# Attention block and low-rank linear layer on one core: two key and query tiles loaded ahead of the hand-over, and the output projection given a bank and a place of its own

## Chip, cores and metric

One Trainium2 chip, one core. The metric is the device time of the kernel in microseconds (us). The engines are TensorE (PE, with its weight loads as PEld), VectorE (DVE), ScalarE (ACT), GpSimd (POOL) and SyncE (SP), which here issues every DMA.

## What is computed

Input x is 4 x 2048 tokens of width 256, in float32. Cut to what matters:

```python
def attn(h):                                   # 16 heads of 16, one shared key and value head
    q = (h @ Wq.T).reshape(b, t, 16, 16)
    k, v = h @ Wk.T, h @ Wv.T
    logits = einsum('btnh,bsh->bnts', q, k) / 4
    logits = where(abs(i - j) <= 64, logits, -1e30)   # local window of 64 to either side
    return einsum('bnts,bsh->btnh', softmax(logits), v).reshape(b, t, 256) @ Wf.T + bf
x = x + attn(layernorm(x))
x = x + layernorm(x) @ (W + up_aux @ lora_up @ lora_down @ down_aux).T + b
```

## The kernel before

**Two phases.** Phase 1 runs over 16 tiles of 512 tokens (`p1(s, u)`, s is the tile): normalise, transpose, project to queries, keys and values, split queries and keys into three bf16 parts, and store all of it to scratch in DRAM (`q_scratch`, `k_scratch`, `v_scratch`; SP lines 291, 295, 300). SP loads x four tiles ahead (`load_x(s + 4)`, line 264). Phase 2 runs over 64 blocks of 128 tokens (`p2(n, u)`), four blocks to a tile. Every engine has its own instruction list written out in order, and only semaphores tie the lists together. `between` joins the phases: the last two or three steps of phase 1 are interleaved with the first steps of phase 2, with `hand_over` waits.

**A step of phase 2** works on several blocks at once: scores of block n, the key-major scores and exponentials of block c = n-2, the product with v and the output projection of block b = n-3, and the second norm and linear layer of block e = n-4. The names used later:
- `s(j)`, line 491, j = 0..5: scores in query-major order, for the row maximum. VectorE reduces each with `mx_(j)` (line 777). GpSimd splits the maxima in `mp` (lines 867 to 873), TensorE transposes them (571), ScalarE copies them to `mt` (674), and SP sends them into the operand `qs` (359) for the block's `st`.
- `st(j)`, lines 510 and 516, j = 0..4: scores in key-major order. ScalarE exponentiates them with `ex(j)` (653 and 656, tile `pr` for the last).
- `times_v` and `times_rest` (527, 535): the product with v, into `pvbank`. VectorE transposes it to `ot` (784), takes the reciprocal of the sum (789) and writes the normalised `on` (792).
- TensorE transposes `on` (586), ScalarE copies it to `onT` (685), TensorE multiplies by Wf (594) into `dbank`, and VectorE adds the residual: `x2` (805).
- TensorE transposes `x2` (562), ScalarE copies `x2T` (669), TensorE applies the linear layer (576) into the same `dbank`, ScalarE scales it to `yl` (680), and GpSimd adds to `ob` (900).

In one TensorE step the order is: waits for the query operand of block n (`s_qs`) and the key operand (`s_kc`), `times_v`, `times_rest`, s(0), transposes of x2, s(1), st(0), st(1), transpose of mp, linear layer, s(2), st(2), st(3), transposes of on, s(3), s(4), projection by Wf, s(5), st(4).

**Loading for phase 2.** A tile's queries come by `q_load` in six DMAs (line 317), its keys by `k_load` in seven (329 and 331). GpSimd's `keys` (853, 855) and ScalarE's copy (691; VectorE's 816 for block 0) lay them out per block. Before the change tile 0 is loaded in SP's steps 10 to 13, its keys last, and tile 1 partly in steps 14 and 15 and partly after the loop, its keys behind two waits for stored values.

## Time and profile before

| | us |
|---|---|
| three runs, median (lowest to highest) | 565.43 (564.45 to 566.16) |
| profiled execution, its own time | 566.99 |
| its span, first to last instruction | 565.1 |
| mean granted TensorE clock of the span | 0.974 of full |
| instructions in the span | 16742 |
| DMA moved in the span | 81.09 MB |

The span is what the trace covers; the rest of the time lies around it. The trace has phase 1 up to about 100 us, the hand-over to about 137 us, 60 regular steps of phase 2 to about 540 us, and a drain of 25 us. Starts and durations in the timeline are microseconds from the span's start; a bracket behind a row is the idle time of that engine just before it and who ended it.

### The profile page before, as it was taken

The numbers are of one execution on the slowest core, as the hardware profiler recorded it, in microseconds if no ns is written. First come the engines' busy times: TensorE is split into PE (matmuls) and PEld (weight loads), VectorE is DVE, ScalarE is ACT, GpSimd is POOL, SyncE is SP. The second block draws the span as 40 slices with busy tenths as digits, with TensorE's granted clock in tenths as the row PEclk, the third lists the DMA queues.
The fourth block names the chain that finished last, engine by engine and source line by source line (L and its number), as shares of the span: only waits on it lengthen the run. The fifth ranks groups of instructions, "written<-read, shape, count | busy, mean of one in ns | idle before, by whom it ended". The sixth has DMA issues, their size and how long they took to land.

```text
span 565.1 us, 16742 instructions
## 1 busy us (share of the span) xinstructions
PE 521.1 (92%) x4700; PEld 334.3 (59%) x4700; DVE 421.4 (75%) x1116; ACT 359.4 (64%) x786; POOL 389.3 (69%) x852
## 2 busy tenths in 40 slices
PE   3999999339999999999999999999999999999995
PEld 2455555125666666666666666666666666666663
DVE  6888896436777777778787777877887877777852
ACT  1566777215766766666677767666676777766762
POOL 1567777424777777777777777777777777777763
PEclk9999999758999999999999999999999999999999
DMA  7499988684645665755555565655656566572211
GB/s 227 165 256 296 286 266 282 202 180 78 130 99 129 135 141 107 151 120 122 127 114 131 112 133 111 140 134 110 142 125 136 120 122 145 126 147 62 61 32 38
DMA packets 144898, 81.09 MB, mean 143 GB/s; under 512 B 101818, under 2 KB 130272, under 8 KB 144864
## 3 DMA queue, kind: packets, MB, share of 16 engines
q1 hardware_dynamic: 144864, 80.69, 59.9%
q8 instruction: 16, 0.26, 0.2%
q14 instruction: 18, 0.15, 0.1%
HBM read 56.12 MB, written 23.76 MB: 141 GB/s over the span
## 4 chain that ended last, share of the span: by engine, by line
PE 63%; issue 11%; ACT 9%; SPq 6%; POOL 6%; DMA 2%; DVE 2%; ACTq 0%; POOLq 0%; DVEq 0%
PE qbank L594 12%; PE pvbank L527 10%; PE bank L491 8%; PE qbank L576 7%; PE pvbank L535 7%; PE bank L510 6%; PE bank L516 4%; ACT onT L685 4%; PE qbank L421 3%; SPq L329 3%; POOL qp L840 2%; PE qbank L562 2%; ACT pm L653 2%; POOL rs L831 2%; DMA qs<-mt 1%
## 5 line engine op out<-in xcount | busy, mean ns | idle before, releaser
L777 DVE TENSOR_REDUCE mx<-bank 128x3 f32<-128x432 f32 (+1 forms) x384 | 199.6, 547 | 49.8 <-PE bank L491 49.4
L653 ACT ACTIVATE pm<-bank 128x512 f32<-128x512 f32 x256 | 153.6, 601 | 20.8 <-PE bank L510 15.2
L491 PE MATMUL bank<-kg,qs 113*128 113x144 bf16 x1024 | 122.0, 231 | 9.8 <-POOL ke L855 6.5
L491 PEld LDWEIGHTS bank<-kg,qs 113*128 113x128 bf16 x1024 | 79.8, 99 | 48.4 <-issue 29.0
L669 ACT COPY x2T<-qbank 128x256 f32<-128x256 f32 x64 | 23.9, 373 | 111.9 <-PE qbank L562 111.9
L510 PE MATMUL bank<-qs,kg 116*128 116x256 bf16 x512 | 78.3, 274 | 8.9 <-DMA qs<-mt 8.5
L784 DVE STREAM_TRANSPOSE ot<-pvbank 128x512 f32<-128x512 f32 x64 | 45.9, 717 | 46.1 <-PE pvbank L535 46.1
L594 PE MATMUL qbank<-wf,onT 128*128 128x256 f32 x256 | 72.4, 405 | 7.6 <-ACT onT L685 1.9
L867 POOL TENSOR_TENSOR mp<-mx,zero 128x16 bf16<-128x16 f32 x64 | 14.2, 222 | 90.9 <-DVE mx L777 90.9
L527 PE MATMUL pvbank<-pm,vm 128*32 128x256 f32 x1024 | 69.3, 389 | 1.4 <-issue 1.4
L576 PE MATMUL qbank<-wcen,x2T 128*128 128x256 f32 x256 | 69.3, 393 | 0.9 <-ACT x2T L669 0.9
L691 ACT COPY qs<-qin 96x1024 f32<-96x1024 f32 x63 | 65.9, 1046 | 0.0
L421 PE MATMUL qbank<-xnT,wq 128*128 128x512 f32 x128 | 63.5, 621 | 0.0
L853 POOL COPY kg<-kt 97x576 f32<-97x576 f32 x64 | 53.0, 829 | 6.3 <-DMA kt<-in_edge_row 6.3
L594 PEld LDWEIGHTS qbank<-wf,onT 128*128 128x128 f32 x256 | 43.3, 189 | 23.1 <-ACT onT L685 19.8
L510 PEld LDWEIGHTS bank<-qs,kg 116*128 116x128 bf16 x512 | 44.3, 97 | 15.1 <-DMA qs<-mt 8.4
L900 POOL TENSOR_TENSOR ob<-yl,x2b 128x256 f32<-128x256 f32 x64 | 46.2, 722 | 6.6 <-ACT yl L680 6.6
L885 POOL TENSOR_TENSOR xr<-xr,bf_bc 128x256 f32<-128x256 f32 x64 | 46.8, 732 | 4.3 <-DMA xr<-in_x 4.3
L877 POOL TENSOR_TENSOR x2b<-x,b_bc 128x256 f32<-128x256 f32 x64 | 46.5, 727 | 4.7 <-DVE x L805 4.5
L576 PEld LDWEIGHTS qbank<-wcen,x2T 128*128 128x128 f32 x256 | 43.5, 190 | 5.0 <-ACT x2T L669 1.7
L840 POOL TENSOR_TENSOR qp<-qr,qp 128x512 bf16<-128x512 f32 x32 | 36.8, 1161 | 13.2 <-ACT qp L634 12.7
L535 PE MATMUL pvbank<-pr,vbd 64*128 64x256 f32 x256 | 45.5, 432 | 0.0
(76 smaller groups left out, 799.8 us busy)
## 6 DMA issues: line engine op xcount, KB each, us to landing
qin<-q_scratch SPq DMA_DIRECT2D x96, 256.0 KB, 4.0
q_scratch<-qp SPq DMA_DIRECT2D x16, 768.0 KB
vm<-v_scratch SPq DMA_DIRECT2D x64, 144.0 KB, 3.5
xt<-in_x SPq DMA_DIRECT2D x16, 512.0 KB, 4.9
xr<-in_x SPq DMA_DIRECT2D x32, 256.0 KB, 4.1
out_y<-ob SPq DMA_DIRECT2D x32, 256.0 KB, 2.6
kt<-k_scratch SPq DMA_DIRECT2D x96, 24.0 KB
k_scratch<-kp SPq DMA_DIRECT2D x16, 96.0 KB
```

Source lines behind the costliest of these rows:

```text
L421: mm = pe.matmul(qbank[:, h], wq[:, c, h * P:(h + 1) * P], xnT[:, par, c], start=(c == 0), stop=(c == FC - 1))
L491: mm = pe.matmul(tile[:, (i - first) * GWIN:(i - first + 1) * GWIN], qs[0:KMASK, u % RING, g, 8 * hp:8 * hp + 8].rearrange("k h q -> k (h ...
L510: mm = pe.matmul(tile[:, i * 256:(i + 1) * 256], kg[0:KALL, sl, 2 * j + i, 0:P // 2].bitcast(BF16), queries(2 * j + i), start=(i == 0), st ...
L527: pe.matmul(pvbank[k * VW:(k + 1) * VW, a, 0:256], vm[:, u % RING, g], pm[:, u % 2, g], start=True, stop=False, skip_group_check=True)
L535: pe.matmul(pvbank[:, a, 0:256], vbd[rows, u % 2].rearrange("p g c -> p (g c)"), pr[rows, u % 2], start=False, stop=True, skip_group_check ...
L576: mm = pe.matmul(dbank[:, 0:WIDTH], x2T[:, k], wcen[:, k], start=(k == 0), stop=(k == FC - 1))
L594: mm = pe.matmul(dbank[:, 0:WIDTH], onT[:, k], wf[:, k], start=(k == 0), stop=(k == FC - 1))
L653: act.activation(pm[:, par, 2 * j:2 * j + 2].rearrange("p g c -> p (g c)"), tile[:, :], ACT.Exp, scale=SCALE).then_inc(s_ex, 1)
L691: act.copy(qs[0:KROWS, ua % RING], q_rows(ua % BPT, ua // BPT % 2)).then_inc(s_qs, 1)
L777: dve.tensor_reduce(mx[:, u % 2, first:past], sbank[j % 2][:, 0:(past - first) * GWIN].rearrange("p (k c) -> p k c", c=GWIN), AX.X, ALU.ma ...
L840: pool.tensor_tensor(qp[:, u, 2, h], qr[:, h], qp[:, u, 1, h], ALU.subtract).then_inc(s_q3, 1)
L853: pool.tensor_copy(kg[0:KEDGE, sl % RING], bass.AP(kt, sl // BPT % 2 * (KT // 2) + at, [[2 * KT // 2, KEDGE], [GQ // 2, GROUPS], [1, GWIN ...
```

## The change

Two edits. SP loads key tile 0 in step 7, query tile 0 in steps 8 to 10, query tile 1 in steps 11 to 13 and key tile 1 in step 14, and the stored values are waited for ahead of `loads(0, 0)`. In phase 2 the attention output is normalised directly after its transpose on VectorE, its TensorE transposes stand directly behind the linear layer's matmuls, the projection writes to the free half of the first bank of `pvbank` and stands between s(3) and s(4), and x2 is added between mx_(3) and mx_(4). ScalarE copies onT ahead of yl, and lays out the queries after ex(4). The product with v stands ahead of TensorE's waits for the next block's operands, and gains a wait for x2 of the block before it, since both use the bank.

```diff
+        wfbank = pvbank[:, 0, 256:512]
@@ SP
             def first_tiles(s):
-                if s == 10:
+                if s == 7:
                     sp.wait_ge(s_halo, 16 * 4)
                     for i in range(3):
                         sp.wait_ge(s_stq[i], 16 * S_DMAS)
-                if s in (10, 11):
-                    q_load(0, 0, s - 10, s - 9)
-                elif s in (12, 13):
-                    q_load(0, 0, 2 * (s - 11), 2 * (s - 10))
-                elif s in (14, 15):
-                    q_load(1, 1, 2 * (s - 14), 2 * (s - 13))
-                if s == 13:
                     k_load(0, 0)
+                elif 8 <= s < 11:
+                    q_load(0, 0, 2 * (s - 8), 2 * (s - 7))
+                elif 11 <= s < 14:
+                    q_load(1, 1, 2 * (s - 11), 2 * (s - 10))
+                elif s == 14:
+                    k_load(1, 1)
...
-            loads(0, 0)
-            q_load(1, 1, 4, Q_DMAS)
             for i in range(2):
                 sp.wait_ge(s_stv[i], 16)
-            k_load(1, 1)
+            loads(0, 0)
             loads(1, 1)
@@ PE, times_v
                     wait(pe, s_ot, n)
+                    if a == 0:
+                        wait(pe, s_x2, n)
                     wait(pe, s_ex, STU * n + 2 * (a + 1))
@@ PE, p2
                     if there(c, BLOCKS):
                         scores_t(c, uc, j)
 
+                if there(b, BLOCKS):
+                    times_v(b, ub)
+                    times_rest(b, ub)
                 if there(n, BLOCKS):
                     wait(pe, s_qs, n + 1)
                     wait(pe, s_kc, n + 1)
-                if there(b, BLOCKS):
-                    times_v(b, ub)
-                    times_rest(b, ub)
                 s(0)
                 if there(e, BLOCKS):
                     wait(pe, s_x2, e + 1)
@@ PE, p2
                                  idb[:]).then_inc(s_mtp, 1)
                 if there(e, BLOCKS):
                     wait(pe, s_x2T, e + 1)
+                    wait(pe, s_yl, e)
                     for k in range(FC):
                         mm = pe.matmul(dbank[:, 0:WIDTH], x2T[:, k], wcen[:, k], start=(k == 0), stop=(k == FC - 1))
                     mm.then_inc(s_ffn, 1)
-                s(2)
-                st(2)
-                st(3)
                 if there(b, BLOCKS):
                     wait(pe, s_on, b + 1)
                     wait(pe, s_mt, seen(b + 3))
@@ PE, p2
                     for k in range(FC):
                         mm = pe.transpose(trbank[:, k * P:(k + 1) * P], on[:, k], idf[:])
                     mm.then_inc(s_ntp, 1)
+                s(2)
+                st(2)
+                st(3)
                 s(3)
-                s(4)
                 if there(b, BLOCKS):
                     wait(pe, s_onT, b + 1)
-                    wait(pe, s_yl, b)
+                    wait(pe, s_x2, b)
                     for k in range(FC):
-                        mm = pe.matmul(dbank[:, 0:WIDTH], onT[:, k], wf[:, k], start=(k == 0), stop=(k == FC - 1))
+                        mm = pe.matmul(wfbank, onT[:, k], wf[:, k], start=(k == 0),
+                                       stop=(k == FC - 1))
                     mm.then_inc(s_wf, 1)
+                s(4)
                 s(5)
                 st(4)
 
@@ ACT, p2
                     wait(act, s_m[(u - 3) % RING], 16 * ((m - 2) // RING + 1))
                     act.copy(mt[:, (u - 1) % 2], trbank[0:PARTS * UNITS, 0:P // 2].bitcast(BF16)).then_inc(s_mt, 1)
                 ex(1)
+                if there(b, BLOCKS):
+                    wait(act, s_ntp, b + 1)
+                    wait(act, s_wf, b)
+                    act.copy(onT[:].rearrange("p h (g q) -> p g h q", q=GQ),
+                             trbank[:, 0:WIDTH].rearrange("p (g h q) -> p g h q", h=2, q=GQ)).then_inc(s_onT, 1)
                 if there(e, BLOCKS):
                     wait(act, s_ffn, e + 1)
                     wait(act, s_rs2, e + 1)
                     wait(act, s_ob, e - 1)
                     act.mul(yl[:, u % 2], dbank[:, 0:WIDTH], rs2[:, u % 2:u % 2 + 1]).then_inc(s_yl, 1)
                 ex(2)
-                if there(b, BLOCKS):
-                    wait(act, s_ntp, b + 1)
-                    wait(act, s_wf, b)
-                    act.copy(onT[:].rearrange("p h (g q) -> p g h q", q=GQ),
-                             trbank[:, 0:WIDTH].rearrange("p (g h q) -> p g h q", h=2, q=GQ)).then_inc(s_onT, 1)
                 ex(3)
+                ex(4)
                 if there(a, BLOCKS):
                     wait(act, s_qin, 16 * Q_DMAS * (a // BPT + 1))
                     wait(act, s_stp, STU * (a - 3))
                     act.copy(qs[0:KROWS, ua % RING], q_rows(ua % BPT, ua // BPT % 2)).then_inc(s_qs, 1)
-                ex(4)
 
             def hand_over(n):
                 if n == 0:
@@ DVE, p2
                     wait(dve, s_pv, 2 * (b + 1))
                     wait(dve, s_on, b)
                     dve.transpose(ot[:].rearrange("p a h c -> p (a h c)"), pvbank[:, :, 0:256]).then_inc(s_ot, 1)
-                mx_(0)
-                mx_(1)
                 if there(b, BLOCKS):
                     wait(dve, s_ot, b + 1)
                     dve.reciprocal(rden[:], ot[:, :, :, HD]).then_inc(s_rd, 1)
@@ DVE, p2
                                       ot[:, :, :, 0:HD].rearrange("p a h d -> p (a h) d"),
                                       rden[:].rearrange("p a h -> p (a h)").unsqueeze(2).to_broadcast([P, HEADS, HD]),
                                       ALU.mult).then_inc(s_on, 1)
+                mx_(0)
+                mx_(1)
                 mx_(2)
                 mx_(3)
-                mx_(4)
-                mx_(5)
                 if there(b, BLOCKS):
                     wait(dve, s_wf, b + 1)
                     wait(dve, s_xb, b + 1)
                     wait(dve, s_xtp, b - 1)
                     wait(dve, s_x2b, b - 1)
-                    dve.tensor_tensor(x2[:, pb], dbank[:, 0:WIDTH], xr[:, (u - 3) % XRING], ALU.add).then_inc(s_x2, 1)
+                    dve.tensor_tensor(x2[:, pb], wfbank, xr[:, (u - 3) % XRING], ALU.add).then_inc(s_x2, 1)
+                mx_(4)
+                mx_(5)
+                if there(b, BLOCKS):
                     wait(dve, s_x2, b + 1)
                     dve.bn_stats(st2[:], x2[:, pb]).then_inc(s_st2, 1)
                     wait(dve, s_st2, b + 1)
```

## Rows read from the trace of the kernel before

**Rows 1.** Page, part 1: busy time, share of the span, instructions.

```profile
PE 521.1 (92%) x4700; PEld 334.3 (59%) x4700; DVE 421.4 (75%) x1116; ACT 359.4 (64%) x786; POOL 389.3 (69%) x852
```

**Rows 2.** Windows: busy by engine, granted clock, DMA share, GB/s.

```profile
73.98:79.30 5.32, 5.32 (x34) 2.78 (x33) 4.84 (x18) 3.74 (x11) 4.15 (x5) 1.00 0.92 296
79.30:84.64 5.34, 5.34 (x34) 2.78 (x33) 4.87 (x19) 3.76 (x11) 4.15 (x5) 1.00 0.86 275
...
128.00:131.00 3.00, 2.66 (x28) 0.88 (x25) 1.25 (x3) 1.48 (x3) 1.43 (x5) 0.50 0.32 50
...
301.07:307.71 6.64, 6.54 (x67) 4.43 (x66) 5.26 (x13) 4.60 (x10) 5.04 (x13) 1.00 0.75 164
```

**Rows 3.** Timeline of SP's queue: start, duration, line, tile.

```profile
64.23 1.21 SPq L300 DMA_DIRECT2D v_scratch<-vn  x1
66.16 0.38 SPq L264 DMA_DIRECT2D xt<-in_x  x1
...
100.00 3.80 SPq L329 DMA_DIRECT2D kt<-k_scratch  x6
...
104.33 0.36 SPq L291 DMA_DIRECT2D q_scratch<-qp  x1
...
105.40 1.23 SPq L300 DMA_DIRECT2D v_scratch<-vn  x1
...
122.46 0.86 SPq L359 DMA_DIRECT2D qs<-mt  x1
```

**Rows 4.** Timeline, all engines, 97 to 125 us.

```profile
97.46 2.27 POOL L840 TENSOR_TENSOR qp<-qr,qp 128x512 bf16<-128x512 f32 x2 [0.90 <-ACT qp L634]
...
106.64 0.24 POOL L855 COPY ke<-kt 97x64 f32<-97x64 f32 x1
...
124.93 1.03 PE L510 MATMUL bank<-qs,kg 116*128 116x256 bf16 x4 [8.10 <-DMA qs<-mt]
```

**Rows 5.** VectorE's timeline at tile 12, and tile xt.

```profile
71.98 1.39 DVE L719 BATCH_NORM_STATS2 st<-xt 128x6 f32<-128x256 f32 x4
```

```profile
DMA to landing us min/median/max: 3.6/4.9/6.1
```

**Rows 6.** Timeline of one regular step of phase 2, all engines.

```profile
306.08 1.07 PE L527 MATMUL pvbank<-pm,vm 128*32 128x256 f32 x16
...
307.71 0.36 PE L491 MATMUL bank<-kg,qs 113*128 113x144 bf16 x3
307.85 0.72 DVE L784 STREAM_TRANSPOSE ot<-pvbank 128x512 f32<-128x512 f32 x1 [0.64 <-PE pvbank L535]
...
309.50 0.23 DVE L789 RECIPROCAL rden<-ot 128x16 f32<-128x16 f32 x1
...
309.77 0.48 DVE L792 TENSOR_TENSOR on<-ot,rden 128x256 f32<-128x256 f32 x1
309.77 0.35 PE L491 MATMUL bank<-kg,qs 113*128 113x144 bf16 x3
...
309.96 0.60 PE L510 MATMUL bank<-qs,kg 116*128 116x256 bf16 x4
...
311.30 0.73 PEld L594 LDWEIGHTS qbank<-wf,onT 128*128 128x128 f32 x4 [0.29 <-ACT onT L685]
...
311.62 1.05 ACT L691 COPY qs<-qin 96x1024 f32<-96x1024 f32 x1
...
312.72 0.59 PEld L527 LDWEIGHTS pvbank<-pm,vm 128*32 128x32 f32 x16 [0.18 <-ACT qs L691]
...
312.88 0.38 ACT L656 ACTIVATE pr<-bank 128x256 f32<-128x256 f32 x1 [0.21 <-PE bank L516]
```

**Rows 7.** Timeline of the drain, last block.

```profile
557.52 1.13 PE L594 MATMUL qbank<-wf,onT 128*128 128x256 f32 x4 [0.61 <-ACT onT L685]
558.69 0.42 DVE L805 TENSOR_TENSOR x<-qbank,xr 128x256 f32<-128x256 f32 x1 [2.42 <-PE qbank L594]
...
559.17 0.44 PE L562 MATMUL qbank<-idf,x 128*128 128x128 f32 x2 [0.52 <-DVE x L805]
```

## The prediction

> **What bounds the kernel now.** I read the page first: TensorE is busy for 92% of the span and no other engine for more than 75% [rows 1], so what counts is where TensorE stops, and for whom. The windows then split the span. Phase 1 is full on TensorE in each step of 5.33 us, with DMA at 0.86 to 0.92 of its time [rows 2]. The timeline of the hand-over shows two holes. First the scores of block 0 wait for key tile 0: SP issues `k_load(0, 0)` last, at 100.00, and GpSimd is ready with it at 106.64 + 0.24 = 106.88 [rows 3, 4], though its own work for step 14 ended at 97.46 + 2.27 = 99.73. Then TensorE stands for 8.10 us, until 124.93, for the maxima of block 0 (`qs<-mt`), which SP issues only at 122.46, because query and key loads of tile 1 lie ahead of it in the queue [rows 3, 4]. The clock is at half speed still at 128 to 131 us [rows 2].
>
> Third, a regular step. From `times_v` at 306.08 to the next at 312.72 are 6.64 us; there are 60 such steps. The weight-load queue is idle 0.29 us for onT ahead of the projection and 0.18 us for the query copy ahead of `times_v` [rows 6]. Everything else in that step is TensorE's own work. VectorE (5.25 of 6.64 us) and GpSimd (5.04) have room [rows 2], so their order matters and their sum does not.
>
> **Edit 2, the regular step.** Count from the start of `times_v`. It starts the same, and its result is transposed on VectorE from 307.85, that is 1.77, to 2.49. Reciprocal and `on` now follow at once. From the start of the one to the end of the other is 309.77 + 0.48 - 309.50 = 0.75, with a hand-off of 0.04: `on` is ready at 3.28. TensorE reaches the place directly behind the linear layer at 309.77, that is 3.69 [rows 6]. So the transposes of `on` wait for nothing. ScalarE's copy is then hidden behind s(2), st(2), st(3) and s(3), and the 0.29 us stall goes.
>
> TensorE needs from `times_v` to the projection 311.30 - 306.08 = 5.22 now. Off go 0.29 of stall and s(4), three matmuls: 309.96 - 309.77 = 0.19 for a group of three [rows 6]. That leaves 4.74. Now the added wait: `times_v` needs x2. In the drain, projection start to x2 start is 558.69 - 557.52 = 1.17, x2 takes 0.42, and TensorE starts 0.06 behind its end [rows 7]: 1.65. The new cycle is 4.74 + 1.65 = **6.39 us**. What TensorE has to do meanwhile, s(4), s(5) and st(4), is shorter: without any wait the step would be 6.64 - 0.29 - 0.18 = 6.17. So x2 is late by about 0.2 us, the whole of TensorE's queue (`times_v`, `times_rest`, s(0)) stands behind it, and x2 ends the cycle in place of onT and the query copy. I take 6.39, since each link is a row: 60 x 0.25 = **15 us** saved. Bounds: 0.47 x 60 = 28 if the wait is free, and nothing if some other link restores 6.64.
>
> What is late next? The exponential `pr` starts 0.16 into the step and takes 0.38; the moved query copy of 1.05 us then ends at 1.59, and s(0), now the first to need it, comes at 307.71, that is 1.63 [rows 6]. That is just hidden. mx_(0), now behind `on`, has from 3.28 until s(2), which follows the transposes: thin too. VectorE adds x2 ahead of mx_(4) and mx_(5), so the maxima of a block end about 0.6 us later and GpSimd's chain with them. It is idle for 6.64 - 5.04 = 1.6 us of a step [rows 2], which covers it. onT ahead of yl costs yl one copy, behind which only the output store waits. `wait s_yl` ahead of the linear layer asks for a yl of the block before, done since most of a step: nothing. In the drain both gains and the x2 wait meet, so I count zero there.
>
> **Edit 1, the hand-over.** Nothing on GpSimd waits for a load any more. Its step 14 ends at 99.73, and SP follows: the stores of q and k (104.33 to 105.40, 1.07 us), the store of v (1.27 with its gap) bring it to 102.1. `k_load(1, 1)` costs what `k_load(0, 0)` cost, 104.33 - 100.00 = 4.33: 106.4 [rows 3]. Its wait for `s_kc` is for the first `keys`, which GpSimd has ready by 100.8. Behind it lie the three stores of step 15 (2.3: 108.7), the load of xr and one of vm (about 1.1), and one more store (1.0). The maxima of block 0 go out at about 110.9 instead of 122.46: **11.5 us** earlier. They exist by then, since the scores start about 6 us earlier. All else is shifted with that transfer.
>
> The price is in phase 1. `k_load(0, 0)` stands in SP's queue from 64.23 + 1.21 = 65.44 for 4.33 us, ahead of the load of x for tile 12, which goes at 66.16 now and will at 69.8. That load needs 4.9 us to land (3.6 at best), so 74.7, and VectorE wants the tile at 71.98 [rows 3, 5]: a stall of 2.7 us (1.4 at best). TensorE has no slack there [rows 2], so all of it is lost. Then steps 8 to 10 each move two query copies of 256 KB beside everything else, 0.52 MB; at the 296 GB/s of the fullest step that is 1.8 us each, 5.3 us in all. The window with one such copy moved no more per second (275) than the one without [rows 2], so I don't take DMA to have room. The 2.7 us stall and 0.9 us of slack (71.98 - 66.16 - 4.9) absorb 3.6 of it. I take a loss of 2.7 + 1.7 = **4.4 us**; bounds 1.4 and 8.0.
>
> The Trainium skill, DMA: Bandwidth & Descriptors, HWDGE ordering under Queues, rings and completion order, says that each engine consumes its descriptors in ring order, which would put the x tiles behind the query copies as I have it; no row above shows the order. The same page's Specifications give about 358 GB/s from HBM to a core. By that, a step of 1.48 + 0.52 = 2.0 MB takes 5.6 us instead of 5.33, an estimated 0.8 us over three steps, and the loss would be 2.7. The trace's fullest step has 296, so I stay with the rows.
>
> The clock: four key-major matmuls took 1.03 us at half clock and 0.60 at full [rows 4, 6]. If it stayed high, the 6 us of work from 124.93 to 131 would shrink by up to 2.5 us. TensorE is still lightly used in the shorter hand-over, so this is between 0 and 2.5; I take 1.
>
> **Sum.** 15 + 11.5 - 4.4 + 1 = 23 us, from the profiled execution's own 566.99 (span 565.1 and 1.9 around it) to 544. The median of the runs is 1.6 below the profiled one: 565.4 - 23 = **542 us**.
>
> **Rivals.**
> - Both edits pay, as above, with 537 to 547 as its own range: 0.54.
> - The step stays near 6.64: the wait for x2, the query copy (0.04 us of cover) or the transfer of the maxima behind seven key issues takes the stall over. For it: those links and `on` (3.28 for 3.69) have under 0.5 us of cover. Against it: each comes out hidden. Only 8 us stay: 557. Chance 0.13.
> - Phase 1 gives the hand-over back: every x tile from 12 on is late, loss 8 or more. For it: DMA at 0.92 [rows 2]. Against it: only four x tiles are left to load by then. 547 to 551: 0.13.
> - The x2 wait is nearly free and phase 1 loses 2 us: step 6.2, 28 + 11.5 - 2: 528 to 534. For it: the duration of a matmul's end is a model, so the 1.17 may hold some cover. 0.09.
> - Slower than before: the x2 loop overruns. It holds the head of TensorE's queue, so a late onT or `on` comes back a full turn later. The hand-over nets 8.1, which is 0.135 us a step: it decides from a step of 6.78, that is if the loop through x2 is 0.39 longer than I count, for instance with onT 0.5 us late. A step of 6.95 gives 576. Against it: ScalarE has 1.3 us a step free. 0.07.
> - The remaining 0.04 is no change.
>
> **Range.** 533 to 555: it takes in the first case, the phase 1 case and half of the two beside them. A difference under 0.3% (1.7 us) can't be told from none. Faster 0.89, same 0.04, slower 0.07.
>
> **What would show it.** The step: `times_v` to `times_v` at 6.39; an idle time of TensorE ahead of line 527 released by VectorE's x2, of about 0.2; none ahead of 594; 586 directly behind 576 without a wait on `on`; s(0) not waiting for line 691. The hand-over: first scores at about 101 us plus the loss of phase 1, `qs<-mt` issued near 111 plus the loss. Phase 1: VectorE's line 719 waits for xt by 2 to 4 us at tile 12, and less at 13 to 15. I am wrong if x tiles keep coming late, if the clock falls for longer than before, or if line 510 waits for `qs<-mt` in every fourth block: a step shorter by 0.25 leaves less time for it, while the 4.33 us of key issues ahead of it stay as long.

## The result, and the profile after

The changed kernel takes 560.09 us (four runs, 558.64 to 562.26) against 565.46 us (four runs, 564.45 to 566.16) before: a ratio of 0.990, 95% interval 0.988 to 0.993. It is faster by 5.4 us, where 23 were forecast, and 560.09 lies outside the range of 533 to 555. The profiled execution took 562.26 us, the longest of the four, its span 560.4, mean granted clock 0.970, so the two spans compared below differ by 4.7 us.

Page, part 1, of the changed kernel. TensorE is still the engine that is full, at 93%; the next, VectorE, is at 76%.

```profile
PE 518.9 (93%) x4700; PEld 348.1 (62%) x4700; DVE 423.8 (76%) x1116; ACT 360.7 (64%) x786; POOL 380.0 (68%) x852
```

Timeline of one regular step of the changed kernel, to be laid beside [rows 6].

```profile
302.23 1.07 PE L528 MATMUL pvbank<-pm,vm 128*32 128x256 f32 x16
...
304.01 0.72 DVE L787 STREAM_TRANSPOSE ot<-pvbank 128x512 f32<-128x512 f32 x1 [0.74 <-PE pvbank L536]
...
305.05 0.42 DVE L793 TENSOR_TENSOR on<-ot,rden 128x256 f32<-128x256 f32 x1
...
306.02 0.38 PE L585 MATMUL qbank<-idf,on 128*128 128x128 f32 x2
...
306.44 0.37 ACT L682 COPY onT<-qbank 128x256 f32<-128x256 f32 x1 [0.23 <-PE qbank L585]
...
307.00 0.73 PEld L595 LDWEIGHTS pvbank<-wf,onT 128*128 128x128 f32 x4
...
307.06 1.07 PE L595 MATMUL pvbank<-wf,onT 128*128 128x256 f32 x4
...
308.18 0.42 DVE L806 TENSOR_TENSOR x<-pvbank,xr 128x256 f32<-128x256 f32 x1 [0.31 <-PE pvbank L595]
...
308.82 0.62 PEld L528 LDWEIGHTS pvbank<-pm,vm 128*32 128x32 f32 x16 [0.38 <-issue]
308.85 1.07 PE L528 MATMUL pvbank<-pm,vm 128*32 128x256 f32 x16
```

The reader is to see two things. The stall for onT ahead of the projection is gone, as forecast. And the queue of weight loads is now idle for 0.38 us ahead of the product with v, which starts 0.25 us after x2 has ended (308.18 + 0.42 = 308.60, then 308.85). The step is 308.85 - 302.23 = 6.62 us, where it was 6.64. Idle time that is given as "issue" here is still a wait: its releaser is told by the rows around it, not by the bracket.

The timeline of TensorE again: the first, the second and the last product with v of the changed kernel.

```profile
127.65 1.92 PE L528 MATMUL pvbank<-pm,vm 128*32 128x256 f32 x16
...
135.54 1.07 PE L528 MATMUL pvbank<-pm,vm 128*32 128x256 f32 x16
...
547.61 1.07 PE L528 MATMUL pvbank<-pm,vm 128*32 128x256 f32 x16 [0.42 <-DVE x L806]
```

Before, these stood at 129.22, 137.09 and 553.06. From the second to the last, 62 steps, are 547.61 - 135.54 = 412.1 us, where there were 416.0: 3.9 us less. The second starts 1.6 us earlier. Both together are the 5.5 us by which the last one is earlier. The span is only 4.7 us shorter: the end of the kernel takes 0.7 us longer (560.4 - 547.61 = 12.8 us, where it was 565.1 - 553.06 = 12.0), as the last linear layer takes 1.97 us, at a granted clock of 0.63 (554 to 556.5 us), where it took 1.13 at 1.00.

Phase 1 and the hand-over of the changed kernel, SP's queue, for [rows 3]:

```profile
65.21 4.90 SPq L330 DMA_DIRECT2D kt<-k_scratch  x6
70.57 0.28 SPq L332 DMA_DIRECT2D kt<-in_edge_row  x1
70.90 0.38 SPq L265 DMA_DIRECT2D xt<-in_x  x1
...
110.43 4.04 SPq L330 DMA_DIRECT2D kt<-k_scratch  x6
...
118.46 2.36 SPq L301 DMA_DIRECT2D v_scratch<-vn  x1
120.93 0.86 SPq L360 DMA_DIRECT2D qs<-mt  x1
```

VectorE at the x tiles 12, 13 and 15, for [rows 5] (tile 14 waited 0.64):

```profile
74.92 1.40 DVE L722 BATCH_NORM_STATS2 st<-xt 128x6 f32<-128x256 f32 x4 [3.33 <-DMA xt<-in_x]
...
82.48 1.41 DVE L722 BATCH_NORM_STATS2 st<-xt 128x6 f32<-128x256 f32 x4 [2.15 <-DMA xt<-in_x]
...
95.38 1.41 DVE L722 BATCH_NORM_STATS2 st<-xt 128x6 f32<-128x256 f32 x4 [1.42 <-DMA xt<-in_x]
```

TensorE in the hand-over, for [rows 4]: the last group of query projections of phase 1 (at 96.85 before), the first scores (at 107.03 before) and the first key-major scores (at 124.93 before).

```profile
104.28 3.70 PE L419 MATMUL qbank<-xnT,wq 128*128 128x512 f32 x8
...
108.54 0.54 PE L489 MATMUL bank<-kg,qs 113*128 113x144 bf16 x6 [0.55 <-POOL ke L859]
...
123.36 1.03 PE L508 MATMUL bank<-qs,kg 116*128 116x256 bf16 x4 [5.01 <-DMA qs<-mt]
```

Phase 1 ends 7.4 us later, and the first scores, which lost their wait of 6.47 us for key tile 0, are 1.5 us later than before all the same. The maxima leave at 120.93 instead of 122.46, and TensorE has them 1.6 us earlier.

Windows of both kernels over the last part of phase 1, and of the changed kernel in the hand-over (stretch, its length, busy time of PE, PEld, DVE, ACT and POOL, granted clock, DMA share, GB/s); first before, then after:

```profile
60.00:80.00 20.00, 19.94 (x115) 10.31 (x113) 18.42 (x66) 14.46 (x35) 15.65 (x19) 1.00 0.88 270
80.00:100.00 20.00, 20.00 (x125) 10.29 (x124) 13.56 (x44) 14.12 (x34) 14.96 (x19) 1.00 0.84 271
```

```profile
60.00:80.00 20.00, 16.57 (x99) 8.61 (x98) 15.16 (x53) 11.53 (x28) 12.63 (x16) 0.92 0.70 208
80.00:100.00 20.00, 18.26 (x101) 9.27 (x100) 14.38 (x51) 11.17 (x27) 12.28 (x15) 0.91 1.03 325
...
120.00:130.00 10.00, 6.24 (x45) 3.51 (x47) 1.95 (x4) 3.79 (x7) 3.92 (x11) 0.50 0.48 100
```

From 80 to 100 us TensorE was busy all the time before, and for 18.26 of 20 us after, at a granted clock of 0.91. DMA moved 325 GB/s there, so the transfers were not simply queued at 296 GB/s. But its engines were full, at a share of 1.03, after a stretch of 0.70 in which the key issues held SP. x tiles 13 to 15, issued at 75.86, 81.26 and 87.33, are used 6.6, 7.3 and 8.0 us later, where 4.9 us was the median before.

### The profile page after: what moved, and what is told of

It reads as the page before. It is cut to its first block, busy times and chain, and to the rows that moved or that the text cites. A ratio compares the mean times of both kernels' runs of the same rounds, so it can differ in the third digit from the quotient of the medians.

```text
span 560.4 us, 16862 instructions
## 1 busy us (share of the span) xinstructions
PE 518.9 (93%) x4700; PEld 348.1 (62%) x4700; DVE 423.8 (76%) x1116; ACT 360.7 (64%) x786; POOL 380.0 (68%) x852
## 4 chain that ended last, share of the span: by engine, by line
PE 79%; issue 7%; POOL 4%; DVE 3%; DMA 3%; SPq 2%; ACT 1%; POOLq 0%; DVEq 0%
PE pvbank L528 12%; PE bank L489 12%; PE qbank L578 11%; PE pvbank L595 11%; PE bank L508 10%; PE pvbank L536 7%; PE qbank L419 3%; PE bank L514 3%; PE qbank L563 3%; PE qbank L585 3%; DMA xt<-in_x 2%; POOL qp L844 2%; POOL rs L835 1%; PE qbank L572 1%; PE bank L442 1%
## 5 line engine op out<-in xcount | busy, mean ns | idle before, releaser
L656 ACT ACTIVATE pm<-bank 128x512 f32<-128x512 f32 x256 | 145.8, 600 | 16.3 <-PE bank L508 10.5
L489 PE MATMUL bank<-kg,qs 113*128 113x144 bf16 x1024 | 119.7, 230 | 4.0 <-DVE mx L780 3.5
L489 PEld LDWEIGHTS bank<-kg,qs 113*128 113x128 bf16 x1024 | 82.7, 99 | 39.6 <-issue 22.5
L578 PE MATMUL qbank<-wcen,x2T 128*128 128x256 f32 x256 | 71.5, 402 | 1.0 <-ACT x2T L672 0.9
L595 PE MATMUL pvbank<-wf,onT 128*128 128x256 f32 x256 | 69.0, 392 | 0.5 <-ACT onT L682 0.5
L528 PEld LDWEIGHTS pvbank<-pm,vm 128*32 128x32 f32 x1024 | 31.8, 110 | 34.1 <-issue 26.3
L659 ACT ACTIVATE pr<-bank 128x256 f32<-128x256 f32 x64 | 24.6, 385 | 38.8 <-PE bank L514 38.8
L806 DVE TENSOR_TENSOR x<-pvbank,xr 128x256 f32<-128x256 f32 x64 | 27.2, 425 | 26.5 <-PE pvbank L595 26.5
L595 PEld LDWEIGHTS pvbank<-wf,onT 128*128 128x128 f32 x256 | 43.5, 190 | 4.6 <-ACT onT L682 1.3
```

The lines of the kernel that those rows point to most:

```text
L489: mm = pe.matmul(tile[:, (i - first) * GWIN:(i - first + 1) * GWIN], qs[0:KMASK, u % RING, g, 8 * hp:8 * hp + 8].rearrange("k h q -> k (h ...
L528: pe.matmul(pvbank[k * VW:(k + 1) * VW, a, 0:256], vm[:, u % RING, g], pm[:, u % 2, g], start=True, stop=False, skip_group_check=True)
L578: mm = pe.matmul(dbank[:, 0:WIDTH], x2T[:, k], wcen[:, k], start=(k == 0), stop=(k == FC - 1))
L595: mm = pe.matmul(wfbank, onT[:, k], wf[:, k], start=(k == 0), stop=(k == FC - 1))
L656: act.activation(pm[:, par, 2 * j:2 * j + 2].rearrange("p g c -> p (g c)"), tile[:, :], ACT.Exp, scale=SCALE).then_inc(s_ex, 1)
```

## The experiments

e1 to e12 were timed beside the kernel before, whose median was between 565.75 and 565.90 us then; beside the changed kernel it was 565.46. A row stands for 4 to 6 executions, that of e1 for 12. The last two columns come from the timeline: the start of the last query projections of phase 1, and the time from the second to the last product with v (62 steps). Both are of the one profiled execution: kernels with the same loads in phase 1 (changed, e1, e3, e4, e5 and e12) end it between 103.03 and 104.44, and e9 and e11, also alike there, differ by 2.2 us, so smaller differences in that column show nothing.

| kernel | us, median (lowest to highest) | ratio to before, 95% | end of phase 1 | 62 steps |
|---|---|---|---|---|
| before | | | 96.85 | 416.0 |
| changed | 560.09 (558.64 to 562.26) | 0.988 to 0.993 | 104.28 | 412.1 |
| e1, loads alone | 565.32 (562.64 to 567.71) | 0.996 to 1.000 | 104.44 | 415.5 |
| e2, order alone | 563.23 (562.21 to 563.60) | 0.993 to 0.997 | 96.94 | 412.0 |
| e3, half 1 of the product first | 546.53 (544.64 to 548.83) | 0.964 to 0.969 | 103.03 | 398.4 |
| e4, wait for x2 last | 557.22 (556.04 to 559.00) | 0.982 to 0.987 | 103.91 | 407.6 |
| e5, e3 with the keys split | 542.73 (541.60 to 544.57) | 0.958 to 0.962 | 103.19 | 394.4 |
| e6, query copies behind the x tiles | 561.64 (559.32 to 562.32) | 0.990 to 0.994 | 100.49 | 412.7 |
| e7, late loads | 562.57 (561.41 to 564.47) | 0.993 to 0.997 | 96.41 | 412.6 |
| e8, keys of tile 1 behind the maxima | 559.61 (558.20 to 563.29) | 0.987 to 0.993 | 103.77 | 412.4 |
| e9, e5 with spread loads | 537.14 (535.86 to 538.26) | 0.946 to 0.951 | 98.18 | 394.5 |
| e10, changed with spread loads | 554.17 (552.77 to 559.67) | 0.976 to 0.980 | 101.56 | 412.7 |
| e11, e9 with a store moved | 534.90 (534.78 to 535.70) | 0.943 to 0.947 | 100.39 | 394.2 |
| e12, changed with that store moved | 561.69 (560.22 to 563.63) | 0.990 to 0.995 | 103.88 | 412.8 |

**Each edit alone.** e1 is the kernel before with SP's part of the diff, and e2 the changed kernel with SP's part taken back.

> Only the edit to SyncE's loads, on the kernel before. Theory A (each edit moved little by itself: the loads took 7.4 us out of phase 1 by late x tiles and gave about 9 back at the hand-over; the new order took 0.02 us off a step): 563 to 565, VectorE waiting for xt by 7 to 8 us in all at tiles 12 to 15, steps of 6.64 us. Rival B (the new order hides a gain of the loads, or the loads would be better without it): 558 to 561, the time of the whole change. Rival C (the loads lose by themselves): 567 or more.

> Only the new order of phase 2, on the kernel before, SyncE's loads as before. Theory A: steps of 6.62 instead of 6.64 us, hand-over as before with its 8 us stall, 563 to 565. Rival B (the order makes all of the gain): 559 to 561, which needs steps of 6.55. Rival C (the order loses): above 566.

The loads alone bring 0.6 us and the order alone 2.7. The traces say the same: in e1 the 62 steps are as before, the end of phase 1 and the start of the key-major scores as in the changed kernel (123.19 us). In e2 it is the reverse: the 62 steps are those of the changed kernel, and the hand-over has its old wait, 8.15 us to 124.93. So each edit is responsible for its own stretch, and each gave little. The two gains are 3.3 us together, where both edits at once bring 5.4; the traces can't place the rest, since the profiled execution of e2 was its fastest, at 562.21 us, and that of the changed kernel its slowest, at 562.26.

**The wait for x2.** The product with v writes half 0 of `pvbank` first, which is the bank that also holds the projection of the block before. e3 writes half 1 first, so the wait for x2 stands in front of the second eight matmuls, not at the head of the queue. e4 leaves the halves as they are and puts the wait for x2 behind the wait for the exponentials.

```diff
--- e3
-                for a in range(2):
+                for a in (1, 0):
                     wait(pe, s_ot, n)
                     if a == 0:
                         wait(pe, s_x2, n)
-                    wait(pe, s_ex, STU * n + 2 * (a + 1))
+                    wait(pe, s_ex, STU * n + 4)
--- e4
                     wait(pe, s_ot, n)
+                    wait(pe, s_ex, STU * n + 2 * (a + 1))
                     if a == 0:
                         wait(pe, s_x2, n)
-                    wait(pe, s_ex, STU * n + 2 * (a + 1))
```

> The changed kernel, with the two halves of the product with v in the other order: first the half in the second bank, whose place nobody shares, then the half in the bank where x2 is read. The wait for x2 is kept, but eight matmuls stand ahead of it. Theory X (the late x2 at the head of TensorE's queue sets the step, with about 0.3 us from its end to the first weight load): step 6.35 to 6.40, 60 x 0.25 = 15 us less, 543 to 547. Rival Y (TensorE's own matmuls and its sequencer fill the step, x2 comes along in time by chance): step stays 6.60 to 6.62, 559 to 561. Rival Z (the halves need the fourth exponential first and wait for it instead): 6.6 with an idle time released by line 656.

> The changed kernel, with the wait for x2 put behind the wait for the exponentials, as the last one ahead of the first matmul with v. Theory X2 (part of the missing 0.19 us is the sequencer: waits that stand by themselves, 51 ns each and about 0.1 apart, come after the one for x2): step 6.50 to 6.55, time 4 to 7 us less, 553 to 556. Rival Y2 (the order of waits doesn't matter, the delay is the signal of VectorE to TensorE or the matmuls in front): 6.62, 559 to 561.

e3, timeline. The next product with v starts at 294.97, while x2 is still under way (294.60 + 0.42 = 295.02), and the following one at 301.31, 6.34 us later.

```profile
294.60 0.42 DVE L806 TENSOR_TENSOR x<-pvbank,xr 128x256 f32<-128x256 f32 x1 [0.30 <-PE pvbank L595]
...
294.86 0.66 PEld L528 LDWEIGHTS pvbank<-pm,vm 128*32 128x32 f32 x16
...
294.97 1.04 PE L528 MATMUL pvbank<-pm,vm 128*32 128x256 f32 x16
```

That is 13.6 us for two lines, and 13.7 us of it are in the 62 steps (412.1 to 398.4). The place of this one wait was worth about what I had forecast for the whole edit of phase 2.

e4, timeline, and then the stand-alone waits on TensorE's sequencer between the end of x2 and the weight load, first of the changed kernel (from 308.6 us), then of e4 (from 301.2 us): count, and minimum, median and maximum in ns.

```profile
300.80 0.42 DVE L806 TENSOR_TENSOR x<-pvbank,xr 128x256 f32<-128x256 f32 x1 [0.30 <-PE pvbank L595]
...
301.34 0.62 PEld L528 LDWEIGHTS pvbank<-pm,vm 128*32 128x32 f32 x16 [0.28 <-issue]
301.37 1.07 PE L528 MATMUL pvbank<-pm,vm 128*32 128x256 f32 x16
```

```profile
L68 PEldq EVENT_SEMAPHORE  x2: 51/51/51, 308.6 to 308.7; - x2
```

```profile
L68 PEldq EVENT_SEMAPHORE  x1: 51/51/51, 301.3 to 301.3; - x1
```

One wait fewer behind the late one: the weight load follows x2 by 301.34 - 301.22 = 0.12 us instead of 308.82 - 308.60 = 0.22, and the step is 6.51 us instead of 6.62. The wait behind, for exponentials that were already there, still cost 0.1 us. The 62 steps are 4.5 us shorter, where 0.11 in each would be 6.8, and the time, 557.22, lies slightly above what was expected of it: 14 of the 62 steps take 6.67 us or more, and two of these wait for `qs<-mt` (0.17 and 0.85 us).

**The transfer of the maxima inside the loop.** In e3 the list of waits counts 11 waits of line 508 for `qs<-mt`, 8.2 us in all, where the changed kernel has the one of the hand-over. The other ten are of 0.15 to 0.88 us and stand four or eight steps apart (26 or 52 us), in the step where SP has seven key issues ahead of that transfer. e5 issues four in one step and three in the next.

```diff
...
                 if u % BPT == 1 and later:
-                    k_load(t, par)
+                    k_load(t, par, 0, 4)
+                if u % BPT == 2 and later:
+                    k_load(t, par, 4)
```

> The variant with the second half first, and SyncE's seven key loads of a tile issued four in one block step and three in the next instead of all at once. Theory M (with x2 out of the way, the transfer of the maxima, issued behind two query and seven key loads, is late in about one step of four and costs the 0.2 us by which those steps exceed 6.35): line 508 no longer waits for qs<-mt in the regular steps, 2 to 4 us less, 542 to 545. Rival N (the longer steps come from elsewhere, code loading at the loop's end or DMA traffic itself): no change, 545 to 548.

The list of waits, of e3 and then of e5: total, times, longest.

```profile
PE bank L508 <- DMA qs<-mt: 8.2, 11, 5.0
```

```profile
PE bank L513 <- DMA qs<-mt: 5.4, 1, 5.4
```

The ten waits are gone and the 62 steps are 4.0 us shorter (398.4 to 394.4); the time is 3.8 us less. So the last "I am wrong if" of the prediction is real for a step near 6.35. At 6.62 us it costs hardly anything: no such wait stands in the loop of the changed kernel, and a single one of 0.5 to 0.7 us in those of e6, e7, e10 and e12.

**Phase 1 and the hand-over.** Three kernels each move some of the loads that stood in the way of the changed kernel. The lines that e7 and e8 take out are partly left out here.

```diff
--- e6: queries of tile 0 in steps 11 to 13, of tile 1 in 14, keys of tile 1 in 15
-                elif 8 <= s < 11:
-                    q_load(0, 0, 2 * (s - 8), 2 * (s - 7))
                 elif 11 <= s < 14:
-                    q_load(1, 1, 2 * (s - 11), 2 * (s - 10))
+                    q_load(0, 0, 2 * (s - 11), 2 * (s - 10))
                 elif s == 14:
+                    q_load(1, 1, 0, Q_DMAS)
+                elif s == 15:
                     k_load(1, 1)
--- e7: keys of tile 0 in step 11, its queries in 12 and 13, all of tile 1 behind the first maxima
+                elif s == 11:
                     k_load(0, 0)
+                elif 12 <= s < 14:
+                    q_load(0, 0, 3 * (s - 12), 3 * (s - 11))
...
             step(2, 2)
+            q_load(1, 1, 0, Q_DMAS)
+            k_load(1, 1)
--- e8: only the keys of tile 1 behind the first maxima
-                elif s == 14:
-                    k_load(1, 1)
...
             step(2, 2)
+            k_load(1, 1)
```

> The changed kernel, key tile 0 still loaded in step 7, but every query load and key tile 1 only from step 11 on, when the last x tile has been issued. Theory P (two separate prices in phase 1: 3.3 us for the key issues ahead of the x load of tile 12, and about 4.2 us for query copies ahead of x tiles 13 to 15): VectorE waits for xt by 3 to 3.5 us at tile 12 and by under 0.5 at the others, first scores at about 104 us, and 557 to 559. Rival Q (one price: once tile 12 is late, the others are late too, whatever is queued): waits of 1 to 2 us at tiles 13 to 15 remain, first scores at 108, 560 to 562.

> The changed kernel with no load for phase 2 before step 11 (key tile 0 in step 11, query tile 0 in steps 12 and 13), and tile 1's queries and keys behind the first transfer of maxima. Theory P: VectorE waits for xt as little as before the change (about 2 us in the whole span), first scores at 102 to 105, the first qs<-mt issued at 112 to 114 instead of 120.9, and 551 to 555, if the second transfer of maxima, now behind 13 loads, costs no more than 3 us. Rival R (the clock or DMA traffic in the hand-over sets its length, not the order in SyncE's queue): 558 to 561.

> The changed kernel with one thing moved: key tile 1 loaded behind the first transfer of maxima instead of in step 14. Theory S (the seven issues ahead of qs<-mt are what TensorE waits for): qs<-mt issued 4 us earlier, line 508 starting at about 119 instead of 123.4, 555 to 557. Rival T (the second transfer of maxima, behind the seven issues now, is late by as much): 559 to 561.

e6, timelines of VectorE and TensorE:

```profile
74.29 1.41 DVE L722 BATCH_NORM_STATS2 st<-xt 128x6 f32<-128x256 f32 x4 [2.38 <-DMA xt<-in_x]
...
106.76 0.69 DVE L820 COPY qs<-qin 96x1024 f32<-96x1024 f32 x1 [5.54 <-DMA qin<-q_scratch]
...
107.71 0.54 PE L489 MATMUL bank<-kg,qs 113*128 113x144 bf16 x6 [3.52 <-DVE qs L820]
```

With no query copy ahead of them, x tiles 13 to 15 are not late any more, and tile 12, behind the seven key issues, still is: phase 1 ends 3.8 us earlier than in the changed kernel. Then the first scores wait for the queries, and the gain is gone. The Trainium skill, DMA: Bandwidth & Descriptors, HWDGE ordering, says that each DMA engine consumes its descriptors in ring order; that x tiles are late behind query copies and on time ahead of them agrees with it. The count of late tiles, 4 against 1, does not separate this order from plain traffic, for in e6 the DMA share from 80 to 100 us is 0.82 and not 1.03.

e7, timeline of TensorE. Nothing of phase 1 is lost, the first key-major scores start 5.2 us earlier than in the changed kernel, and the second block's then wait for loads that now lie ahead of its own maxima.

```profile
118.21 1.03 PE L507 MATMUL bank<-qs,kg 116*128 116x256 bf16 x4 [2.31 <-DMA qs<-mt]
...
129.81 1.03 PE L507 MATMUL bank<-qs,kg 116*128 116x256 bf16 x4 [3.75 <-DMA qs<-mt]
```

e8, SP's timeline. The keys of tile 1 held SP for 4.5 us ahead of the maxima; without them the maxima leave only 2.3 us earlier. For 2.2 us SP now stands idle (109.73 to 111.96), until the stores of step 15 have their data, and the store of v that is left ahead takes 3.17 us instead of 2.36.

```profile
115.36 3.17 SPq L301 DMA_DIRECT2D v_scratch<-vn  x1
118.64 0.84 SPq L360 DMA_DIRECT2D qs<-mt  x1
```

All three end within 2.5 us of the changed kernel and above what was expected of them (557 to 559, 551 to 555, 555 to 557), and e6 and e8 can't be told from it. In e8 the second transfer of the maxima, now behind the keys, leaves at 125.63 where it left at 124.82, later by less than its rival asks; the time is the rival's all the same.

**Loads spread out.** e9 (on e5) and e10 (on the changed kernel) issue the same 26 loads one to four at a time over steps 5 to 14, between the load of x and the stores of a step. Shown are the added lines of SP's steps; `k_load` takes a first and a last DMA as in e5.

```diff
+                if isinstance(s, int) and s >= 5 and s < TILES:
+                    first_tiles(s)
...
+                if 5 <= s < 8:
+                    k_load(0, 0, (0, 3, 6)[s - 5], (3, 6, K_DMAS)[s - 5])
+                if 6 <= s < 12:
+                    q_load(0, 0, s - 6, s - 5)
+                if s == 9:
+                    sp.wait_ge(s_k, 16 * K_DMAS)
+                if 9 <= s < 12:
+                    k_load(1, 1, (0, 3, 6)[s - 9], (3, 6, K_DMAS)[s - 9])
+                if 12 <= s < 15:
+                    q_load(1, 1, 2 * (s - 12), 2 * (s - 11))
```

> The same spread loads on the variant with the second half first and the later key loads split (542.7 us). Theory P2: 532 to 535. Rival R2: 538 or more.

> The changed kernel with the same early loads, but spread and put behind the x load of their step instead of ahead of the next one: keys of tile 0 three, three and one in steps 5 to 7, keys of tile 1 so in steps 9 to 11, queries of tile 0 one a step in steps 6 to 11, queries of tile 1 two a step in steps 12 to 14. Theory P2 (the hand-over's gain was eaten by late x tiles, and by the seven key issues ahead of the maxima; neither is needed): VectorE waits for xt by under 3 us in all, first scores at 101 to 102 instead of 108.5, qs<-mt issued at 109 to 111 instead of 120.9, 549 to 552. Rival R2 (phase 1 has no DMA time for 1.8 MB more, wherever the issues stand): x tiles late by 4 us or more in all, first scores at 105 or later, 555 or more.

Both gain, 5.6 and 5.9 us, with the 62 steps unchanged: 394.5 and 412.7. Phase 1 ends 2.7 us earlier in e10 than in the changed kernel, and the first maxima leave 4.4 us earlier (116.50). The spread did not bring all x tiles in time: VectorE waits 4.7 us in all for tiles 10 to 15 in e10 (7.5 for 12 to 15 in the changed kernel), and its first scores come at 105.81, which are the signs that the rival R2 named, while the times of both kernels lie between theory and rival, 2 us above the theory. The trace of e10 is of its slowest execution (559.67 us at a mean granted clock of 0.973); the other five took 552.77 to 556.21 at 0.980 to 0.987. e9, timeline of SP:

```profile
109.79 3.40 SPq L303 DMA_DIRECT2D v_scratch<-vn  x1
113.30 0.83 SPq L367 DMA_DIRECT2D qs<-mt  x1
```

**The store ahead of the maxima.** In e9 the maxima are ready at 109.21, and the last store of v holds SP for 3.4 us. e11 and e12 move it behind their transfer, in e9 and in the changed kernel.

```diff
-            p1(TILES, 0)
             sp.wait_ge(s_mask, 16 * len(masks))
             step(2, 2)
+            p1(TILES, 0)
```

> The spread loads with half 1 first and the keys split (537.14 us), and SP's last store of values moved from ahead of the first transfer of the maxima to behind it. In that kernel the maxima of block 0 are copied by 109.21 us, the store holds SP from 109.79 to 113.19, and the transfer goes out at 113.30; TensorE stands 3.48 us for it. Theory V (the store is only in the way, and what it costs is its place in the queue): the transfer goes out at about 109.8, the key-major scores of block 0 start at about 112.3 with hardly a wait, and most of the 3.4 us arrives at the end, as 5.6 of 6.7 did between the two kernels before: 534.0 to 535.0 us. Rival V2 (the slow thing is the traffic on the DMA queues, which fills them whichever DMA is issued): the issue of the maxima itself now takes 3 us or lands late, TensorE still waits over 2.5 us, and the time stays within 1 us of 537.1.

> The changed kernel with that one store moved behind the first transfer of the maxima, and nothing else. There the maxima are copied by 115.37, the store holds SP from 118.46 to 120.82, and the transfer goes out at 120.93; the query maxima could not leave before 118.46, as the key loads of tile 1, three stores and two loads are ahead. Theory V: the transfer goes out at about 118.5, TensorE's wait falls from 5.01 to about 2.6 us, and the time is 2 to 2.4 us below the changed kernel's: 557.5 to 558.5 us. Rival V2: no gain, 559.5 to 561 us.

SP's queue of e12, and what TensorE has of it:

```profile
118.33 2.10 SPq L360 DMA_DIRECT2D qs<-mt  x1
...
122.93 1.03 PE L508 MATMUL bank<-qs,kg 116*128 116x256 bf16 x4 [5.31 <-DMA qs<-mt]
```

The maxima leave 2.6 us earlier than in the changed kernel, but their issue now takes 2.10 us instead of 0.86, and from issue to TensorE are 4.60 us instead of 2.43. TensorE gains 0.4 us. No gain of the kernel is to be seen (561.69). This is what the rival V2 had, that the DMA which comes next is slow there, whichever it is; that the traffic in the queues is the reason wasn't tried by itself. In e11 the issue is 1.65 us and the key-major scores start 1.0 us later than in e9 (116.63 against 115.67), in an execution whose phase 1 ended 2.2 us later with the same loads. Counted from there they come 1.2 us sooner (16.2 against 17.5 us), so theory V may have a part of the 2.2 us by which the time is less. The larger part of the difference between the two traces is in the products with v. First e9, timeline and window, then e11:

```profile
119.96 1.92 PE L537 MATMUL pvbank<-pm,vm 128*32 128x256 f32 x16
...
129.51 1.04 PE L537 MATMUL pvbank<-pm,vm 128*32 128x256 f32 x16
```

```profile
120.00:130.00 10.00, 9.56 (x75) 6.08 (x71) 4.50 (x11) 4.32 (x9) 2.75 (x8) 0.56 0.25 58
```

```profile
120.68 1.04 PE L537 MATMUL pvbank<-pm,vm 128*32 128x256 f32 x16
...
127.03 1.04 PE L537 MATMUL pvbank<-pm,vm 128*32 128x256 f32 x16
```

```profile
120.00:130.00 10.00, 8.77 (x102) 5.77 (x103) 7.62 (x19) 6.03 (x12) 4.76 (x15) 1.00 0.53 95
```

The first step of phase 2 takes 9.55 us at a clock of 0.56 and 6.35 us at 1.00: 3.2 us, more than the whole difference. The profiled execution of e9 was its slowest (538.26 us at a mean granted clock of 0.977); over all executions the clock was 0.977 to 0.984 in e9 and 0.983 to 0.990 in e11. Whether the moved store brings the clock back earlier stays open, as the two kernels were timed in different sets and e12 has no such gain. e11, at 534.90 us, is the fastest kernel of the study, 5.5% under the one before and 4.5% under the changed one.

## Why the prediction was wrong

The sign was right, and the waits that the prediction names are in the trace; several of their sizes were wrong, and with them the time: 23 us were forecast, of which 15 from the step, 7.1 from the hand-over less phase 1, and 1 from the clock. Measured are 3.9 from the steps and 1.6 from all ahead of them, less 0.7 in the drain, which I had counted as zero: there the clock fell for the last linear layer.

- **The added wait, the term that failed.** I wrote "TensorE starts 0.06 behind its end", from one place in the drain [rows 7]. In the loop it starts 0.25 behind it (308.60 to 308.85). Both have a late x2. But in the drain no wait stands by itself on TensorE's sequencer between the end of x2 and the weight load, in e4 there is one, and in the changed kernel there are two; the weight load follows x2 by 0.06, 0.12 and 0.22 us, and the matmul by 0.06, 0.15 and 0.25. The second was tried (e4, 0.10 us); that the first makes up the other 0.09 is my reading of the row in the drain, not shown by a run. "That leaves 4.74" was 307.06 - 302.23 = 4.83. The link from projection to x2 was 1.12 for 1.17. Together 4.83 + 1.12 + 0.42 + 0.25 = 6.62 for 6.39. The forecast gain of 0.25 us a step was all but used up: 0.19 and 0.09 us more in two links, 0.05 less in one.
- **The size of what it replaces.** I took every step as 6.64. Of the 62 steps before, 14 were of 6.91 to 7.15 us; in the changed kernel 6 are, of 6.99 to 7.04; the rest are mostly 6.64 and 6.62. That is where most of the 3.9 us comes from: eight long steps less by about 0.35 are 2.8 us, 0.02 from each of some 50 others 1.0. From the 13th step on they return every eight steps, which is one turn of the loop as it is written out, two to a turn before and one after; why they are long was not tried.
- **What I called hidden, was.** The transposes of `on` follow the linear layer without a stall, the stall for onT ahead of the projection is gone, and s(0) doesn't wait for the query copy in that step: the copy ends at 302.43 + 1.03 = 303.46, and s(0) starts at 303.87, so the cover was 0.4 us and not 0.04. The rival "the step stays near 6.64" at 557 came nearest. It names the wait for x2 first, and that was the link. The step without any such wait was put at 6.17; with the halves swapped it is 6.34 (e3).
- **Phase 1.** Forecast a loss of 4.4, bounds 1.4 and 8.0; measured 7.4 (96.85 to 104.28). Two terms were low. The seven key issues took 70.85 - 65.21 = 5.64 us with their gaps instead of 4.33, so the load of tile 12 left at 70.90 and not at 69.8. It landed in 4.0 us and not 4.9, and VectorE wanted it 0.4 us sooner, at 71.59: it waited 3.33 and not 2.7. Tiles 13 to 15, for which I had 1.7 in all, waited 2.15, 0.64 and 1.42, as they came 6.6 to 8.0 us after their issue. The 296 GB/s that I took as the limit was not one (325), but with a DMA share of 1.03 its engines had no time left. The rival of phase 1, loss 8 or more, holds in place and nearly in size. Neither it nor the x2 rival was given more than 0.13, and both came true. I had priced each with the other at its full value, and no case had both: by my own terms that is 11.5 - 8 + 1 = 4.5 us less than before, 561 us by estimate. That this is close to 560.09 is in part luck, since the hand-over gave less than 11.5, the clock nothing, and the steps 3.9 where it has none.
- **The hand-over.** Forecast: maxima out at 110.9 + 4.4 = 115.3. Measured: 120.93. Of the 5.6 us between them, 3.0 are phase 1's further loss. The rest is in SP's own issues, most of all the last store of v, 2.36 us for the 1.0 that I had (1.4 of the 2.6). e8 and e12 show that this isn't repaired by taking one DMA out of the line. And the swap was a bad one: the wait for key tile 0 fell from 6.47 us to 0.55, and phase 1 lost 7.4.
- **The clock.** I took 1 us of 0 to 2.5. In 120 to 130 us it is 0.50 in both kernels, and in phase 1, where TensorE now stands for x tiles, it fell to 0.91. The first step of phase 2 is 7.87 us before and 7.89 after: in the profiled executions nothing was gained. The other three of the changed kernel ran at a mean clock of 0.974 to 0.983, the profiled one at 0.970, and took 1.2 to 3.6 us less.

## What to carry to other kernels

A late wait at the head of the queue of the engine that is full delays all that stands behind it, and here each further wait behind it cost again; look first whether the work can be ordered so that what is free goes first (here two lines, 13.6 us). Loads that are put earlier are paid for by what stands behind them in the queue: spread them behind the load that is needed next (here 5.6 and 5.9 us), and look at the DMA share of each stretch (here 0.70 while the key issues held the queue, then 1.03). A forecast gain of a few hundredths of a step has to be checked against links in the loop itself, since the same link in the drain may have fewer waits. And rivals that can come true together need a case in which they do.

## What was not expected of the hardware

- A satisfied stand-alone wait on TensorE's sequencer, behind a late one, takes 51 ns and delays the weight load by 0.10 us (0.12 us behind x2 in e4, 0.22 in the changed kernel).
- The issue of one and the same DMA holds SP for very different times: the last store of v took 0.62 us in e6, 2.36 in the changed kernel, and 3.40 in e9; the first transfer of the maxima, of 12 KB, took 0.83 to 0.86 us, and 1.65 and 2.10 in the place of that store (e11, e12). What sets it wasn't tried; the DMA share of the 10 us around it doesn't tell, as from 110 to 120 us it was higher in e6 (0.93) than in the changed kernel (0.56).
- The granted clock of the first step of phase 2 differs from trace to trace, for nearly the same work: the length of that step is 9.97 us (e10), 9.55 (e9), 7.89 (changed), 6.64 (e12), 6.50 (e1) and 6.35 (e11). From 110 to 120 us TensorE was busy for 5.6 us in e9, 5.7 in the changed kernel, 5.3 in e1 and 6.2 in e11, so that alone doesn't tell which gets the clock back early. It is not the kernel alone either: six executions of e10 took 552.77 to 559.67 us, at mean granted clocks of 0.985 and 0.973. What decides it stays open, and it is worth up to 3.3 us in that step (e10 against e12).
